# Quantized weights held as whole numbers in fp32r, with their steps applied behind the matmuls

## The edit

The matrices of q1, k1, v1, q2, k2, v2 and ff1 are kept as whole numbers (the quantized value less its zero point) in fp32r. Their steps are applied later: on ScalarE where values and gates leave PSUM, in the split of the queries into three bf16 parts (there the two steps and the factor of the scores are folded into one), in ff2 and the bias for the hidden half. The exponentials of layer 1 then have no scale. The turned x is kept as two fp32r parts (`xhi` by ScalarE, `xlo` by VectorE in the new `turned_low`), so that each projection has two fp32r matmuls where it had one in fp32; the tiles of the context have three where they had five. The side jobs' places move by some key tiles, the loads of SyncE are reordered, and `vc` has one buffer instead of two.

```diff
...
-SELF_AT = {1: -12, 2: 0, 3: 12}
-EARLY = {"a.t0": 0, "a.t1": 0, "a.q0": 1, "a.q1": 2, "a.k0": 3, "a.k1": 4, "a.v0": 6, "a.v1": 7}
-CROSS_AT = {0: 25, 1: 42, 2: 60, 3: 74}
+SELF_AT = {1: -12, 2: 2, 3: 14}
+EARLY = {"a.t0": 0, "a.t1": 2, "a.q0": 4, "a.q1": 5, "a.k0": 6, "a.k1": 7, "a.v0": 9, "a.v1": 10}
+CROSS_AT = {0: 28, 1: 43, 2: 60, 3: 76}
...
-    for name, d in ([("c.o0", 0), ("c.o1", 2), ("c.t0", 8), ("c.t1", 9)] + [(f"c.g{c}", 10 + c) for c in range(FC)] +
-                    [(f"c.h{c}", 19 + 2 * c) for c in range(FC)] + [("c.y0", 36), ("c.y1", 39)]):
+    for name, d in ([("c.o0", 0), ("c.o1", 2), ("c.t0", 7), ("c.t1", 9)] + [(f"c.g{c}", 11 + c) for c in range(FC)] +
+                    [(f"c.h{c}", 20 + 2 * c) for c in range(FC)] + [("c.y0", 37), ("c.y1", 40)]):
...
+        STEP = (0, 1, 2, 3, 4, 5, 6, 6, 8, 8, 15, 15, 15, 15, 14)
+        STEP_FF1 = 15
+        steps = {**{i: flat(w) for i, (_, w) in enumerate(squares)}, **{i: weights[i] for i in range(6, 10)},
+                 **{10 + i: w[:] for i, (_, w) in enumerate(ff1)}}
+
+        def scale(c):
+
+            return qd[:, 0, c:c + 1]
+
+        def score_scale(key):
+
+            return fold[:, 0:1] if key[1][0] == "a" else fold[:, 1:2]
...
+                sp.dma_start(vc[:], values_x[batch_of(u)][:, :, span(G * DH1 * (u % NG), G * DH1)]) \
+                  .then_inc(s["vc_loaded"], 16)
...
+                    for key in SPLITS:
+                        if PLACE[key] + 2 == now:
+                            store_stack(key)
                     if k == 0 and u >= 1:
                         sp.wait_ge(s["qk1_done"], G * GRP0[u])
                         load_key_heads(u + 1, range(2, G))
+                    if k == 2 and u >= 1:
                         load_key_heads(u + 2, range(2))
                         load_queries(u + 2)
                     if k == 0 and u >= NS and u + 1 < NU:
-                        if u > NS:
-                            sp.wait_ge(s["vg_ready"], u - NS)
+                        sp.wait_ge(s["vg_ready"], u - NS + 1)
                         load_values(u + 1)
...
+                    if i in steps:
+                        then(pool.tensor_scalar(steps[i][:, n0:min(n0 + 1024, n)], q, col(3), None, ALU.add))
+                        continue
...
+                    if i == 14:
+                        then(pool.tensor_scalar(part, part, scale(STEP_FF1), None, ALU.mult))
...
+            for i, (cq, ck) in enumerate(((0, 1), (3, 6))):
+                then(pool.tensor_tensor(fold[:, i:i + 1], scale(cq), scale(ck), ALU.mult))
+            then(pool.tensor_scalar(fold[:], fold[:], DH1 ** -0.5, None, ALU.mult))
+            then(pool.tensor_scalar(ff1b[:, 0:FC], ff1b[:, 0:FC], qd[:, 1, STEP_FF1:STEP_FF1 + 1], None, ALU.mult))
...
-                        pe.matmul(o, cA_hi[:, key], wvA_hi[:], start=True, stop=False)
-                        pe.matmul(o, cA_lo[:, key], wvA_hi[:], start=False, stop=False)
-                        pe.matmul(o, cA_hi[:, key], wvA_lo[:], start=False, stop=False)
-                        pe.matmul(o, cB2[:, key], wvB2[:], start=False, stop=False)
-                        pe.matmul(o, cB2[:, key], wvB_lo[:], start=False, stop=True).then_inc(s["v_mm"], 1)
+                        pe.matmul(o, cA_hi[:, key], wvA[:], start=True, stop=False)
+                        pe.matmul(o, cA_lo[:, key], wvA[:], start=False, stop=False)
+                        pe.matmul(o, cB2[:, key], wvB2[:], start=False, stop=True).then_inc(s["v_mm"], 1)
                     else:
                         i, (k0, kn) = 1 - n // 4, CHK[n % 4]
                         o, key, col = bank(KV_BANKS[pos % 4], kn), span(k0, kn), span(P * i, P)
-                        pe.matmul(o, wkA_hi[:, col], cA_hi[:, key], start=True, stop=False)
-                        pe.matmul(o, wkA_hi[:, col], cA_lo[:, key], start=False, stop=False)
-                        pe.matmul(o, wkA_lo[:, col], cA_hi[:, key], start=False, stop=False)
-                        pe.matmul(o, wkB2[:, col], cB2[:, key], start=False, stop=False)
-                        pe.matmul(o, wkB_lo[:, col], cB2[:, key], start=False, stop=True).then_inc(s["kp_done"], 1)
+                        pe.matmul(o, wkA[:, col], cA_hi[:, key], start=True, stop=False)
+                        pe.matmul(o, wkA[:, col], cA_lo[:, key], start=False, stop=False)
+                        pe.matmul(o, wkB2[:, col], cB2[:, key], start=False, stop=True).then_inc(s["kp_done"], 1)
...
+            def project(key, w, col):
+
+                o = begin_side(key)
+                pe.wait_ge(s["x_lo"], TURN_INDEX[key[0], key[1][0] + ".t1"] + 1)
                 for k in range(2):
-                    wait_side_free(pe, (b, f"{st}.t{k}"))
-
-            def project(key, w, col):
-
-                o = begin_side(key)
-                wait_turned(key[0], key[1][0])
-                for k in range(2):
-                    mm = pe.matmul(bank(o), w[:, k, span(col, P)], xt1[:, k, :], start=(k == 0), stop=(k == 1))
+                    for part, x in enumerate((xhi, xlo)):
+                        mm = pe.matmul(bank(o), w(k, span(col, P)), x[:, k, :], start=(k + part == 0),
+                                       stop=(k + part == 2))
                 mm.then_inc(s["side_full"], 1)
 
             def project_values(key):
 
                 o, half = begin_side(key), int(key[1][3])
-                wait_turned(key[0], "a")
+                pe.wait_ge(s["x_lo"], TURN_INDEX[key[0], "a.t1"] + 1)
                 for q in range(2):
                     for k in range(2):
-                        mm = pe.matmul(ps[:, o, span(D * q, D)], xt1[:, k, span(P * (2 * half + q), P)], wv1[:, k, :],
-                                       start=(k == 0), stop=(k == 1))
+                        for part, x in enumerate((xhi, xlo)):
+                            mm = pe.matmul(ps[:, o, span(D * q, D)], x[:, k, span(P * (2 * half + q), P)], wv1[:, k, :],
+                                           start=(k + part == 0), stop=(k + part == 2))
                 mm.then_inc(s["side_full"], 1)
...
-                        sc.activation(vst[:, n, :], ps[:, o, 0:D], ACT.Copy).then_inc(s["v_evac"], 1)
+                        sc.activation(vst[:, n, :], ps[:, o, 0:D], ACT.Identity, scale=scale(8)).then_inc(s["v_evac"], 1)
...
-                sc.activation(xt1[:, k, :], ps[:, SIDE_AT[key], :], ACT.Identity, scale=lng[:, 2 * st, k:k + 1],
-                              bias=lng[:, 2 * st + 1, k:k + 1]).then_inc(side_free[SIDE_AT[key]], 1)
+                sc.activation(xhi[:, k, :], ps[:, SIDE_AT[key], :], ACT.Identity, scale=lng[:, 2 * st, k:k + 1],
+                              bias=lng[:, 2 * st + 1, k:k + 1]).then_inc(s["x_hi"], 1)
...
-                sc.activation(stg[n % STG][:, 0, :], ps[:, SIDE_AT[key], :], ACT.Copy).then_inc(s["hi_done"], 1)
+                if key[1][2] == "k":
+                    ins = sc.activation(stg[n % STG][:, 0, :], ps[:, SIDE_AT[key], :], ACT.Copy)
+                else:
+                    ins = sc.activation(stg[n % STG][:, 0, :], ps[:, SIDE_AT[key], :], ACT.Identity, scale=score_scale(key))
+                ins.then_inc(s["hi_done"], 1)
...
-                        sc.activation(pe1[:, n % 8, :], ps[:, SCORE_BANKS[n % SCORE_DEPTH], :], ACT.Exp, scale=DH1 ** -0.5) \
+                        sc.activation(pe1[:, n % 8, :], ps[:, SCORE_BANKS[n % SCORE_DEPTH], :], ACT.Exp) \
...
+            def turned_low(key):
+
+                st, k, n = LN_OF[key[1][0]], int(key[1][3]), TURN_INDEX[key]
+                dve.wait_ge(s["x_hi"], n + 1)
+                if n:
+                    dve.wait_ge(s["x_lo"], n)
+                dve.tensor_scalar(xt1[:], ps[:, SIDE_AT[key], :], lng[:, 2 * st, k:k + 1], lng[:, 2 * st + 1, k:k + 1],
+                                  ALU.mult, ALU.add).then_inc(side_free[SIDE_AT[key]], 1)
+                wait_side_free(dve, key)
+                dve.tensor_tensor(xlo[:, k, :], xt1[:], xhi[:, k, :].bitcast(F32), ALU.subtract).then_inc(s["x_lo"], 1)
...
-                dve.tensor_tensor(sr[n % 2][:], ps[:, SIDE_AT[key], :], stg[n % STG][:, 0, :], ALU.subtract) \
-                   .then_inc(side_free[SIDE_AT[key]], 1)
+                if key[1][2] == "k":
+                    ins = dve.tensor_tensor(sr[n % 2][:], ps[:, SIDE_AT[key], :], stg[n % STG][:, 0, :], ALU.subtract)
+                else:
+                    ins = dve.scalar_tensor_tensor(sr[n % 2][:], ps[:, SIDE_AT[key], :], score_scale(key),
+                                                   stg[n % STG][:, 0, :], ALU.mult, ALU.subtract)
+                ins.then_inc(side_free[SIDE_AT[key]], 1)
...
```

More of the change, by code:

```diff
@@ L96 @@
     p = SELF_AT.get(b)
-    for name, d in (("a.t0", 10), ("a.t1", 11), ("a.q0", 12), ("a.q1", 14), ("a.k0", 16), ("a.k1", 18),
+    for name, d in (("a.t0", 9), ("a.t1", 11), ("a.q0", 13), ("a.q1", 15), ("a.k0", 17), ("a.k1", 19),
                     ("a.v0", 20), ("a.v1", 21)):
@@ L100 @@
```

(130 more changed lines are left out.)

## What the kernel has to compute

```python
def attention(x, ctx, qw, kw, vw, ow, ob):          # layer 1, 16 heads of 16
    q, k, v = linear(x, qw), linear(ctx, kw), linear(ctx, vw)      # split into heads
    attn = softmax(einsum("bihd,bjhd->bhij", q, k) * DH ** -0.5)
    return linear(einsum("bhij,bjhd->bihd", attn, v), ow, ob)

def fake_quant_w(w):                                # linear(x, w) = x @ fake_quant_w(w).T
    delta = (max(w) - min(w)) / 255
    zp = round(-min(w) / delta)
    wdq = (clip(round(w / delta) + zp, 0, 255) - zp) * delta
    return w + stop_gradient(wdq - w)

# layer 0: 8 heads of 256 over the context, residual, layer norm; then layer 1:
x = attention(layernorm(x, ln1), layernorm(x, ln1), q1, k1, v1, o1, o1_b) + x
x = attention(layernorm(x, ln2), context, q2, k2, v2, o2, o2_b) + x
h, g = split(linear(layernorm(x, ln3), ff1, b1), 2)
x = linear(h * gelu(g), ff2, b2) + x
```

## The kernel as it stood

| | |
|---|---|
| median (lowest to highest) of 3 runs | 2961.36 us (2957.69 to 2962.91) |
| profiled execution: its time, its span | 2964.2 us, 2962.4 us |
| TensorE matmul busy | 2708.0 us (91%) |
| VectorE busy | 2073.6 us (70%) |
| ScalarE busy | 1286.6 us (43%) |
| GpSimd busy | 339.4 us (11%) |
| mean granted TensorE clock, as a share of full speed | 0.953 |
| chain that ended last | TensorE 78%, VectorE 13%, ScalarE 2% |

### One profiled run, no edit

The page is one execution under the profiler, slowest core; times in us unless marked ns, Lnnn a source line. Parts: engine busy times, 40 slices in busy tenths (PEclk is TensorE's granted clock), DMA queues, the critical chain, the costliest instruction groups (busy, mean ns, idle before and its releaser), DMA issues.

```text
span 2962.4 us, 36484 instructions
## 1 busy us (share of the span) xinstructions
PE 2708.0 (91%) x12260; PEld 1639.9 (55%) x12260; DVE 2073.6 (70%) x3779; ACT 1286.6 (43%) x2304; POOL 339.4 (11%) x208
## 2 busy tenths in 40 slices
PE   3798998999989999999998488889999999999898
PEld 3576877887778777777777223323323233233225
DVE  3799876788768887678883676777777567566532
ACT  0132333333333333333333156663576656656661
POOL 2799001000020000100000100011001000000000
PEclk7799999999999999999999599998999999999999
DMA  8000403001020010200003424332233113113100
GB/s 260 7 15 4 143 12 115 4 7 40 11 99 20 7 40 11 93 26 7 4 1 108 142 78 113 108 105 56 60 78 79 32 32 86 32 32 78 24 14 17
DMA packets 126586, 162.97 MB, mean 55 GB/s; under 512 B 39880, under 2 KB 101068, under 8 KB 124624
## 3 DMA queue, kind: packets, MB, share of 16 engines
q1 hardware_dynamic: 125936, 160.64, 19.0%
q0 software_dynamic: 512, 0.53, 0.1%
HBM read 104.51 MB, written 60.56 MB: 56 GB/s over the span
## 4 chain that ended last, share of the span: by engine, by line
PE 78%; DVE 13%; issue 3%; ACT 2%; SPq 2%; DMA 2%; DVEq 0%; POOL 0%; ACTq 0%; POOLq 0%
PE ps L1080 9%; PE ps L1054 7%; PE ps L1096 7%; PE ps L969 5%; PE ps L852 3%; DVE nmp L1631 3%; PE ps L853 3%; PE ps L854 3%; PE ps L837 3%; PE ps L856 3%; PE ps L855 3%; PE ps L841 3%; PE ps L838 3%; PE ps L839 3%; PE ps L840 3%; PE ps L806 3%
## 5 line engine op out<-in xcount | busy, mean ns | idle before, releaser
L1283 ACT ACTIVATE pe<-ps 128x512 f32<-128x512 f32 x1088 | 583.0, 601 | 315.0 <-PE ps L1096 312.5
L1631 DVE TENSOR_REDUCE nmp<-ps 128x1 f32<-128x401 f32 x1024 | 510.6, 567 | 266.0 <-PE ps L1054 265.6
L1156 ACT ACTIVATE pt<-ps 128x512 f32<-128x512 f32 x416 | 248.7, 598 | 883.3 <-PE ps L841 823.7
L1054 PE MATMUL ps<-ks,qs 96*128 96x401 bf16 (+1 forms) x1280 | 425.3, 362 | 60.2 <-DMA ks<-stack_k 18.3
L1096 PE MATMUL ps<-qs,ks 104*128 104x512 bf16 x1088 | 410.8, 391 | 39.3 <-ACT pe L1283 37.5
L1441 DVE TENSOR_TENSOR acc<-acc,pt 128x512 f32<-128x512 f32 x384 | 276.1, 719 | 203.1 <-ACT ph L1157 195.8
L1054 PEld LDWEIGHTS ps<-ks,qs 96*128 96x128 bf16 x1280 | 126.1, 99 | 363.2 <-DVE nmp L1631 198.2
L1443 DVE TENSOR_TENSOR pl<-pt,ph 128x512 fp32r<-128x512 f32 x416 | 301.5, 725 | 0.0
L1383 DVE TENSOR_REDUCE nmp<-ps 128x1 f32<-128x402 f32 x512 | 271.7, 569 | 26.7 <-PE ps L782 26.3
L1096 PEld LDWEIGHTS ps<-qs,ks 104*128 104x128 bf16 x1088 | 105.0, 98 | 267.7 <-ACT pe L1283 165.7
L1157 ACT ACTIVATE ph<-ps 128x512 fp32r<-128x512 f32 x416 | 246.7, 593 | 0.0
(11 more groups left out here) (223 smaller groups left out, 4109.7 us busy)
## 6 DMA issues: line engine op xcount, KB each, us to landing
ks<-stack_kx SPq DMA_DIRECT2D x64, 364.0 KB, 5.6
stack_kx<-stk SPq DMA_DIRECT2D x48, 416.0 KB
abuf<-scr_a SPq DMA_DIRECT2D x32, 256.0 KB, 2.7
rB<-rden_d SPq DMA_DIRECT2D x32, 256.0 KB, 4.6
ks<-stack_k SPq DMA_DIRECT2D x64, 112.0 KB, 3.7
vc<-values_x SPq DMA_DIRECT2D x16, 416.0 KB, 9.8
stack_q<-stg SPq DMA_DIRECT2D x48, 128.0 KB
stack_k<-stg SPq DMA_DIRECT2D x48, 128.0 KB
```

The source lines that it names most:

```text
L1054: pe.matmul(bank(CHUNK_BANKS[slot % CHUNK_DEPTH], kn), qs[0:MROW, u % QSLOTS, i, span(P * q, P)], ks[0:MROW, key_slot(u, i), span(k0, kn)] ...
L1283: sc.activation(pe1[:, n % 8, :], ps[:, SCORE_BANKS[n % SCORE_DEPTH], :], ACT.Exp, scale=DH1 ** -0.5) \
L1631: dve.tensor_reduce(dst, ps[:, o, 0:m], AX.X, ALU.max, negate=True).then_inc(s["c_free"], 1)
```

## Timing with the edit

New time over old: 0.9967, so close to no change.

The kernel after took 2953.11 us (median of 20 runs, 2941.64 to 2959.49), the kernel before 2962.47 us (20 runs, 2953.7 to 2971.19). The ratio is 0.9967, 95% interval 0.9957 to 0.9977: about 9 us faster, where 68 us had been forecast. Two executions in all, one of the kernel before (5285.0 us) and one of an experiment (11357.59 us), were far slower than every other and are left out of the ratios.

The account below looks back on a forecast made before the run. The prediction took layer 1 to be held by TensorE wherever a projection stands in its order. Its terms, 32 + 19 + 10 + 13 - 6 = 68 us saved, gave 2893 us, range 2866 to 2922.

Parts of the forecast that it names:

- A projection costs 0.81 us less: Layer 1 on TensorE: four fp32r matmuls, 0.23 us apart, take 0.92 us per projection instead of 1.73, 0.81 us less.
- The 40 projections of that stage: Feed-forward inside layer 1's cross stage: its 40 cheaper projections were to save 32 us.
- The 24 projections behind the last unit give 19 us, less 2 us for the passes: Feed-forward behind the cross stage: 24 cheaper projections save 19 us, while VectorE's added passes cost 2 us in the tail.
- mostly hidden: VectorE's two more passes per turned half, about 0.69 us each: mostly hidden, costing 2 us in the tail, about 4 elsewhere.
- The moved loads: Attention units of layer 1: with the longer road from turn to projection, they might stall each unit; about 2990 us.
- the strongest way to the other side: Layer 1: stalled units put the turns' 33 us of VectorE on the path, projections' gain vanishes; about 2990 us; slower 0.04.
- the queries' and keys' own projections: Self stage: 24 projections counted at half of 19 us, entered as 10, since VectorE's maxima share the chain.
- The context's value tiles give 13 us: Context value tiles: five matmuls become three, 0.42 us less each; 2.5 us a batch, all thirteen in the last: 13 us.
- Values in 256 columns gain nothing: Value projections in 256 columns: eight fp32r matmuls at 0.21 us each cost what four fp32 matmuls cost, no gain.
- Exponentials without a scale cost the same: Exponentials of layer 1: dropping their scale should leave their cost the same.

## Review

### Why the prediction was wrong

The forecast was 2893 us (2866 to 2922); the kernel took 2953.11, 0.9967 of the kernel before (0.9957 to 0.9977). **The main cause: the gain of the cheaper projections was real, but two other parts of the same change gave most of it back.** SyncE's new order, with stores of finished stacks ahead of loads and the loads for the unit after next two key tiles later, left TensorE without queries and keys in the self stage (layer 1's self attention; the cross stage is its cross attention); and VectorE's passes that make the low part of x delayed its maxima. With the order alone put back the kernel took 2924.58 us and with the passes alone left out (the projections then see the high part of x and zeros) 2929.49 us, both beside 2958.1 us for the kernel before; with both undone it took 2891.09 us beside 2962.18. That this lies next to the forecast is partly luck: a kernel without the passes does less than the one forecast, whose sum had 6 us for them, and of the terms below some came out smaller and others had not been counted at all.

- **A projection costs 0.81 us less: right.** It fell from 1.83 to 1.04 us in the cross stage, by 0.79. The 40 projections of that stage were to give 32 us; the stage gave 21.8 us, and 33.4 us with the passes left out.
- **The 24 projections behind the last unit give 19 us, less 2 us for the passes: nearly right.** That stage fell by 13.9 us (84.8 to 70.9). The passes cost 2.5 us there. Most of the rest are two short waits of TensorE that the slower projections had hidden: 1.07 us for VectorE's product of the hidden half, which frees a bank of PSUM, and 1.29 us for the sums of the last unit, which go to DRAM and back and are multiplied on GpSimd. Both stand in the timeline of the kernel after, in brackets:

```profile
2888.50 0.50 PE L994 MATMUL ps<-xhi,w 128*128 128x512 f32 x1 [1.07 <-DVE act L1664]
...
2900.97 7.14 PE L1015 MATMUL ps<-wo,on 128*128 128x256 f32 x32 [1.29 <-POOL on L745]
```

- **The passes are "mostly hidden", about 4 us outside the tail: this step failed, by size.** Left out, they gave 11.6 us in the cross stage and 9.2 us in the self stage (16.0 us where SyncE's order was put back too). Each turned half has 0.80 + 0.69 us of them. VectorE's slack had been read off a tile with a projection, of about 5 us; the tile behind a turn has none and takes 3.47 us, of which six maxima fill 2.99, and there 0.84 us of a pair lengthens the tile (to 4.31 us).
- **The moved loads: the step that failed most.** The forecast named them, with the passes, as the strongest way to the other side (about 2990 us) and put nothing for them into the sum. They took 30.3 us of the self stage (402.2 us, against 371.9 with the order put back), and the queries' and keys' own projections, which were to give 10 us, gave nothing there. With both costs undone the self stage was 8.6 us shorter than before, so that term was about right, though the values' gain, told below, is in it too. The same order put into the kernel before, and nothing else, made it 1.028 times as long (3033.22 us): the order is the cost, whatever the projections are. SyncE works in one line: around 1731 us it waited for VectorE's low part, issued six stores, and only then the loads of keys, for which TensorE stood idle 8.05 us. Half of the cost came from the later tile (waits for queries), half from the stores' place (waits for keys): with the loads put back at the first key tile, and the stores still ahead of them, the self stage took 386.9 us.
- **The moved places alone** made the kernel before 1.0033 times as long (2965.36 us beside 2958.1), a smaller cost that the forecast had left out.
- **The context's value tiles give 13 us: wrong, though the stretch up to layer 1's first maxima did get 10.8 us shorter.** The price, 0.21 us a matmul, had been read at 471.78 us, in a stretch of low clock. Stretches of the kernel before (us, then PE, PEld, DVE, ACT and POOL busy, granted clock, DMA, GB/s); in the first the value tiles ahead of the keys begin, the other two lead up to the row that was read and hold it:

```profile
447.00:453.00 6.00, 5.78 (x29) 4.33 (x29) 3.78 (x4) 2.06 (x4) 0.00 (x0) 1.00 0.00 0
...
463.00:469.00 6.00, 2.30 (x17) 2.10 (x16) 5.88 (x5) 1.88 (x6) 5.65 (x1) 0.79 0.49 145
469.00:474.00 5.00, 4.34 (x19) 3.81 (x19) 0.30 (x1) 2.54 (x6) 4.57 (x3) 0.57 0.53 208
```

  TensorE was busy for 2.30 of 6 us, and then the granted clock was 0.57, most of it at the lower level, 1.2 GHz: there the matmuls of 256 columns started 0.21 us apart. The value tiles ahead of the keys, from 451.63 on, run at the full clock of 2.4 GHz, 0.12 us apart. Two matmuls less on six tiles are then 1.4 us a batch, not 2.5. From the first batch's output matmuls to the third's, two whole batches, the kernel gained only 0.9 us (502.60 to 1255.19 before, 493.71 to 1245.38 after), and 1.0 us more up to the last batch's (1596.21 and 1585.36). Most of the 10.8 us came in the first batch, as told below; no run took it apart. They are also the figure of one pair: the first maxima came at 1678.0 to 1681.1 us in three executions with the old weights, at 1670.1 to 1671.2 us in three with the new weights and the passes.
- **Values in 256 columns gain nothing: wrong, by the same price.** Half of a batch's values, eight matmuls in fp32r, takes 1.22 us (from 1812.56), where the four in fp32 took 1.93 (from 1815.10): some 0.7 us on each of eight halves, about 6 us that the sum had at nothing.
- **Exponentials without a scale cost the same: right**, 601 and 600 ns.

What stays open: with both costs undone the kernel was 0.6% of its time better than the sum of the two gains would make it (0.9967 to 0.9771, against 0.9894 and 0.9907 for either alone). A part is the self stage, where the waits for loads had hidden the passes (16.0 us against 9.2); another part lies ahead of layer 1's first maxima, 7.5 us earlier in that profiled execution. Of these, 3.9 us lie behind layer 0's last output matmuls, where the first batch's passes had stood (85.0 us from those matmuls to the maxima, 81.1 without the passes). The other 3.6 us are within the spread of executions: layer 0 is the same in the changed kernel and its four variants, and its last output matmuls started between 1581.79 and 1588.18 us. The single buffer of `vc` wasn't tried by itself; the cross stage, which gained 33.4 us without the passes, leaves it little room. What the passes would cost in another place, or on another engine, wasn't tried.

### What to carry to other kernels

When a change makes one engine's work cheaper and moves the order of a DMA queue along with it, price the queue too: list what each load would now stand behind, and what that waits for. A load that TensorE needs next doesn't belong behind a store that waits for a result just being made. And read the slack of an engine in the tiles where its new work will stand, and the price of a matmul in a stretch with the granted clock of the place where it acts.

### What the runs showed of the hardware

**Elementwise work of GpSimd holds up VectorE.** The timeline of the kernel before in the first batch, while GpSimd quantized the weights:

```profile
230.72 2.40 POOL L652 TENSOR_TENSOR qtmp<-qtmp,w 128x1024 f32<-128x1024 f32 x1
231.14 2.53 DVE L1441 TENSOR_TENSOR acc<-acc,pt 128x512 f32<-128x512 f32 x1 [0.71 <-ACT ph L1157]
233.20 2.71 POOL L653 TENSOR_TENSOR w<-w,qtmp 128x1024 f32<-128x1024 f32 x1
233.60 2.87 DVE L1443 TENSOR_TENSOR pl<-pt,ph 128x512 fp32r<-128x512 f32 x1
```

VectorE's two operations with two inputs, 0.69 us each elsewhere, take 2.53 and 2.87 us and end some 0.6 us behind GpSimd's. The change takes the last two of these operations away for most weights; GpSimd was done at about 267 us instead of 294, and the reciprocal near the end of the first batch's seventh head came 7.1 us earlier (415.68 before, 408.56 after). That is most of the gain in layer 0 for this pair, and the forecast had not counted it; no run isolates it. In four further executions with the change's weights this reciprocal came at 407.81 to 413.35 us, in two with the old ones at 415.40 and 416.32: always earlier, but by 2 to 9 us. The Trainium skill, SBUF — State Buffer, section Terms, says that VectorE and GpSimd share a pair of ports which one instruction holds for its whole length, so that "the loser **fully blocks**"; these rows agree.

**Issuing a DMA can be the dear part.** SyncE issued six stores of a stack in 3.63 us (1730.82 to 1734.45), while the two loads of keys behind them, issued in 0.95 us, were in TensorE's hands at 1738.40, 3.8 us from the start of their issue. The Trainium skill, DMA: Bandwidth & Descriptors, section Issuing engines are not separate DMA queues, calls the time to issue usually small beside the transfer. For one store (0.6 us) these rows agree; six in a row took as long as a load needs from its issue to its use, and the loads behind them had to wait for that too.
